# Outputs stage of a fused macaron block: normalisation moved into the projection's step, pipeline one step shorter, hand-over from the solver by copies and early loads

## The edit

In the outputs loop the normalisation of block n-1 now stands in step n-1's own turn: statistics at part 3, normalisation at part 4 (VectorE), high part ahead of the GELU of part 5 (ScalarE), rest and the two transposing DMAs in the same step. The projection's halves stand at parts 0 and 2 instead of 1 and 3. First and second feed-forward products work on blocks n-2 and n-3, so the loop has one step less (NBLOCK + 5). At the hand-over, ScalarE copies the last rows of the first 16 pairs straight to W and only the other three quarters go by DMA; VectorE copies the last part of the inverse diagonal; v and x of the first two blocks are loaded as soon as the other transfers have landed; the third and fourth quarter of q^T are loaded after those. Engines wait for the three row transfers ahead of the work of block 1. The arithmetic is unchanged.

```diff
--- before.py
+++ after.py
@@ -941,7 +941,10 @@
     nd_done = sem("minus_dinv_done")
     stored = sem("stored")
     e.rows_in = [stored] * 4 if first else [sem(f"last_rows_in{q}") for q in range(4)]
-    e.stored, e.all_stored = stored, 16 * 8 * NW
+    e.stored, e.all_stored = stored, 16 * (8 * NW if first else 8 * (NW - 1) + 2)
+    if not first:
+        e.late_q_in = sem("late_q_in")
+        e.last_d_done = last_d_done = sem("last_dinv_done")
 
     if first:
         w_in = sem("wqv_in")
@@ -1074,13 +1077,14 @@
         def keep_rows(r):
 
             what = "done" if first else "done right"
-            sp.wait_ge(emptied, fill_number[r + 1, what] + 1)
+            if first or r < NW - 1:
+                sp.wait_ge(emptied, fill_number[r + 1, what] + 1)
             if r == NW - 1:
-                sp.wait_ge(half_emptied, 1)
+                sp.wait_ge(half_emptied, 1 if first else 4)
             if not first:
 
                 sp.wait_ge(filled, fill_number[NW - 1, "panel right"] + 1)
-            for q in range(4):
+            for q in range(1 if not first and r == NW - 1 else 0, 4):
                 pairs = slice(NQ * q, NQ * (q + 1))
                 if first:
                     cols = slice(0, W * (r + 1))
@@ -1093,23 +1097,22 @@
         def fetch_q():
 
             sp.wait_ge(diag_done, NW - 1)
-            for g in range(4):
+            for g in range(2):
                 pairs = slice(NQ * g, NQ * (g + 1))
                 sp.dma_start(m.KK[:, pairs], m.qT[pairs].rearrange("n i j -> i n j")).then_inc(stored, 16)
 
         for r in range(NW + 1):
-            if r:
+            if r and (first or r < NW):
                 keep_d(r - 1)
                 if first and r < NW:
                     load_u(sp, r)
-            if r == NW and e.early is not None:
-                e.early(sp)
             if first and r:
                 keep_rows(r - 1)
             if not first and r == NW - 1:
                 fetch_q()
                 for k in range(NW - 1):
                     keep_rows(k)
+                e.early(sp)
             if not first and r == NW:
                 keep_rows(r - 1)
             if first and r < NW:
@@ -1124,11 +1127,8 @@
             sp.wait_ge(q_stored, 16 * NSTEP)
             for s in range(2):
                 sp.wait_ge(v_stored[s], 16 * NSTEP // 2)
-        if e.early is None:
+        if first:
             sp.wait_ge(stored, e.all_stored)
-            if not first:
-                for q in range(4):
-                    sp.wait_ge(e.rows_in[q], 16)
 
     def vector(v):
         links = [0]
@@ -1234,11 +1234,27 @@
         def empty_half():
 
             what = "done" if first else "done right"
+            if not first:
+
+                v.wait_ge(filled, fill_number[NW, what] + 4)
+                for b in range(4):
+                    v.wait_ge(emptied, fill_number[NW, what] + b + 1)
+                    pr = slice(4 * b, 4 * b + 4)
+                    nc.vector.tensor_copy(YR[NW - 1][:, pr], area(NW, what)[:, pr]).then_inc(half_emptied, 1)
+                return
             v.wait_ge(filled, fill_number[NW, what] + 1)
             for b in (2, 3):
                 pr = slice(4 * b, 4 * b + 4)
-                i = nc.vector.tensor_copy((Y if first else YR)[NW - 1][:, pr], area(NW, what)[:, pr])
+                i = nc.vector.tensor_copy(Y[NW - 1][:, pr], area(NW, what)[:, pr])
             i.then_inc(half_emptied, 1)
+
+        def last_d():
+
+            v.wait_ge(turned, NW)
+            for q in range(4):
+                i = nc.vector.tensor_copy(m.dinv[block_of(NW - 1), NQ * q:NQ * (q + 1)],
+                                          dT[NW - 1][rows_of(q), 0:NQ])
+            i.then_inc(last_d_done, 1)
 
         def times_q(r, which):
 
@@ -1260,6 +1276,9 @@
                     times_q(r, QV_OF[r][3:])
             elif first:
                 times_q(r, QV_OF[r])
+            else:
+                last_d()
+                e.early_vector(v)
         empty_half()
 
     def scalar(act):
@@ -1287,6 +1306,12 @@
 
         def empty(r, what):
             work = area(r, what)
+            if not first and r == NW:
+                for b in range(4):
+                    act.wait_ge(filled, fill_number[r, what] + b + 1)
+                    pr = slice(4 * b, 4 * b + 4)
+                    copy(m.W[block_of(NW - 1), pr], work[rows_of(0), pr]).then_inc(emptied, 1)
+                return
             act.wait_ge(filled, fill_number[r, what] + 1)
             for b in range(2 if r == NW else 4):
                 pr = slice(4 * b, 4 * b + 4)
@@ -1385,10 +1410,13 @@
             work = area(r, what)
             src = ZR if what == "done right" else Z
             cols = after(r) if what == "done" and not first else slice(0, P)
-            for p, q in tile_order():
+            for n, (p, q) in enumerate(tile_order()):
                 i = nc.tensor.matmul(work[rows_of(q), p, cols], T_of[(r - 1) % 2][rows_of(q), :, p], src[rows_of(q), p, cols],
                                      start=True, stop=True)
-            i.then_inc(filled, 1)
+                if not first and r == NW and n % NQ == NQ - 1:
+                    i.then_inc(filled, 1)
+            if first or r < NW:
+                i.then_inc(filled, 1)
 
         def inject(work, r, src, cols, dst, alone):
 
@@ -1557,7 +1585,7 @@
     if not first:
         e.works, e.panels, e.Z, e.ZR, e.Tt = works, panels, Z, ZR, Tt[1]
         e.inject_units = inject_units
-    e.emptied, e.half_emptied, e.all_emptied = emptied, half_emptied, len(fill_list)
+    e.emptied, e.half_emptied, e.all_emptied = emptied, half_emptied, len(fill_list) + 3
     e.sync, e.vector, e.scalar, e.tensor = sync, vector, scalar, tensor
     return e
 
@@ -1720,8 +1748,9 @@
 
     group = [P, GROUP, P]
 
-    v0, vd, zT, sc, oT, M = ([m.T[:, 8 * i + 4 * s:8 * i + 4 * s + 4] for s in range(2)] for i in range(6))
-    x = [m.T[:, 48 + 8 * s:56 + 8 * s].rearrange("p (t a) d -> p t (a d)", t=GROUP) for s in range(2)]
+    places = {"v0": (0, 4), "vd": (8, 48), "zT": (12, 52), "sc": (16, 56), "oT": (20, 60), "M": (24, 28)}
+    v0, vd, zT, sc, oT, M = ([m.T[:, at:at + 4] for at in places[y]] for y in ("v0", "vd", "zT", "sc", "oT", "M"))
+    x = [m.T[:, 32 + 8 * s:40 + 8 * s].rearrange("p (t a) d -> p t (a d)", t=GROUP) for s in range(2)]
     x2 = [c.R[:, 16 * s:16 * s + 16].rearrange("p (t a) d -> p t (a d)", t=GROUP) for s in range(2)]
     x2 += [e.panels[:, s, 2048:].rearrange("p (t d) -> p t d", t=BT) for s in range(2)]
     x2 += [e.Tt[:].rearrange("p r x -> p (r x)")[:, 0:BT * D].rearrange("p (t d) -> p t d", t=BT), sb("x5", [P, BT, D])[:]]
@@ -1763,7 +1792,7 @@
         sem(y) for y in ("bn_done", "stats_done", "ve_done", "rstd_done", "xn_done", "xh_done", "xl_done",
                          "x2_plus_bias", "h_done", "g_done", "hl_done", "y_done", "xo_done"))
 
-    NALL = NBLOCK + 6
+    NALL = NBLOCK + 5
 
     def on(n, what, *more):
 
@@ -1789,10 +1818,27 @@
     def early(sp):
 
         sp.wait_ge(e.stored, e.all_stored)
-        load_v(sp, 0)
+        for n in range(2):
+            load_v(sp, n)
         sp.dma_start(bv[:], a["bqkv"][2 * H:].partition_broadcast(P)).then_inc(bv_in, 16)
         sp.dma_start(bo[:], a["bo"].partition_broadcast(P)).then_inc(w_in, 16)
         sp.dma_start(wo[:], a["WoT"]).then_inc(w_in, 16)
+        for n in range(2):
+            load_x(sp, n)
+
+    def early_vector(v):
+        nc.vector.tensor_tensor(s_all[:], m.knorm[:], m.uq[:], ALU.mult).then_inc(s_done_all, 1)
+        v.wait_ge(s_done_all, 1)
+        v.wait_ge(e.last_d_done, 1)
+        v.wait_ge(e.stored, e.all_stored)
+        nc.vector.tensor_tensor(s_over_d[:], s_all[:], m.dinv[:], ALU.mult).then_inc(s_done_all, 1)
+        for s in range(2):
+            nc.vector.memset(M[s], 0.0).then_inc(s_done_all, 1)
+
+    def rows_moved(eng):
+
+        for q in range(1, 4):
+            eng.wait_ge(e.rows_in[q], 16)
 
     def sync(sp):
         def turn(n):
@@ -1807,17 +1853,15 @@
             sp.dma_start_transpose(xTl[s][:].rearrange("p t d x -> p (t d) x"),
                                    xl[:].rearrange("p t d -> p (t d)")).then_inc(turned[s], 16)
 
-        load_v(sp, 1)
-
-        for q in range(4):
-            sp.wait_ge(e.rows_in[q], 16)
-        load_x(sp, 0)
+        for g in range(2, 4):
+            pairs = slice(NQ * g, NQ * (g + 1))
+            sp.dma_start(m.KK[:, pairs], m.qT[pairs].rearrange("n i j -> i n j")).then_inc(e.late_q_in, 16)
         for n in range(NALL):
             if 0 < n < NBLOCK - 1:
                 load_v(sp, n + 1)
-            on(n - 2, turn)
-            if n < NBLOCK - 1:
+            if 0 < n < NBLOCK - 1:
                 load_x(sp, n + 1)
+            on(n - 1, turn)
 
     def gpsimd(pool):
         def scale_v(n):
@@ -1826,6 +1870,10 @@
             nc.gpsimd.tensor_tensor(v0[s], v0[s], bv[:].unsqueeze(1).to_broadcast(group), ALU.add
```

(61 more changed lines are left out.)

## The computation

```python
def _L0_attn_ref(x, Wq, bq, Wk, bk, Wv, bv, Wo, bo):
    Q, K, V = (einsum('btd,hd->bth', x, W) + b for W, b in ((Wq, bq), (Wk, bk), (Wv, bv)))
    A0 = eye(H) ; M0 = zeros(H, H)
    def step(carry, qkv):
        A, M = carry ; q, k, v = qkv
        s_t = sum(k * q) ; u = k / (norm(k) + EPS)
        Au = A @ u ; denom = 1 + sum(u * Au)
        A = A - outer(Au, Au) / denom
        M = M + outer(v, s_t * Au / denom)
        return (A, M), M @ q
    _, O = scan(step, (A0, M0), (Q, K, V))
    return einsum('bth,dh->btd', O, Wo) + bo

def _L0_ffn_ref(x, W1, b1, W2, b2):
    h = gelu(einsum('bsd,fd->bsf', x, _ternary(W1)) + b1, approximate=False)
    return einsum('bsf,df->bsd', h, _ternary(W2)) + b2

x = x + 0.5 * _L0_ffn_ref(_layernorm(x), W1, b1, W2, b2)
x = x + _L0_attn_ref(_layernorm(x), Wq, bq, Wk, bk, Wv, bv, Wo, bo)
x = x + 0.5 * _L0_ffn_ref(_layernorm(x), W1, b1, W2, b2)
```

## The kernel as it stood

| | us |
|---|---|
| time, median of 3 runs | 1056.12 (1053.6 to 1056.25) |
| the profiled execution's own time | 1052.63 |
| its span | 1050.9 |
| TensorE busy in the span | 921.8 (88%) |
| TensorE busy from 780 to 980 us | 200.0 of 200.0, granted clock 1.00 |
| solver's last pivot block turned on VectorE | starts at 704.67 |
| solver's last product on TensorE | 704.94 to 710.51 |
| transfers of the last rows to W | issued from 713.13, first use of W at 718.24 |
| last feed-forward product on TensorE ends | about 1047.0 |

### Profiler output for the unedited kernel

How to read it: one execution, slowest core, us unless ns; L and a number is a source line. 1 busy time by engine, 2 the same in 40 slices (tenths; PEclk the granted TensorE clock), 3 DMA queues, 4 the chain that set the end, 5 groups by cost and what they waited for, 6 DMA issues and landing times.

```text
span 1050.9 us, 28807 instructions
## 1 busy us (share of the span) xinstructions
PE 921.8 (88%) x11675; PEld 710.7 (68%) x11675; DVE 786.2 (75%) x2864; ACT 543.9 (52%) x1096; POOL 304.2 (29%) x256
## 2 busy tenths in 40 slices
PE   4799999999999696688997858855899999999998
PEld 1467777777786576576895645645677777777766
DVE  6778788887769999997697989683665665666663
ACT  5578787787855344123343321101565565665673
POOL 4354535454411000000000000004655455455340
PEclk9899999999999898789998858778999999999999
DMA  5344547646327562245500000555435244243241
GB/s 158 75 101 121 131 141 192 150 111 161 90 89 225 172 159 66 64 124 142 161 2 4 4 4 4 163 122 150 104 86 106 71 106 106 71 109 94 41 81 60
DMA packets 170887, 108.28 MB, mean 103 GB/s; under 512 B 79360, under 2 KB 163712, under 8 KB 170112
## 3 DMA queue, kind: packets, MB, share of 16 engines
q1 hardware_dynamic: 153856, 89.62, 34.5%
q10 hardware_dynamic: 16896, 16.78, 5.1%
HBM read 44.96 MB, written 37.75 MB: 79 GB/s over the span
## 4 chain that ended last, share of the span: by engine, by line
PE 35%; DVE 12%; issue 2%; DMA 2%; ACT 1%; SPq 0%; POOL 0%; DVEq 0%; ACTq 0%
PE ldl_work L2073 10%; PE ldl_work L2061 10%; DVE lane_matrix L1174 3%; DVE ldl_rank_one L1167 3%; PE ldl_work L2045 3%; PE ldl_work L2015 1%; PE ldl_work L2028 1%; PE ldl_work L2029 1%; PE ldl_work L2036 1%; PE ldl_work L1409 1%; DMA ldl_panels<-uT_scratch 1%; PE ldl_work L1655 1%; DVE ldl_odd_row L1156 1%; DVE lane_rows L1200 1%; DVE ldl_lane_dinv L1161 1%
## 5 line engine op out<-in xcount | busy, mean ns | idle before, releaser
L1826 POOL TENSOR_TENSOR T<-T,out_bv_rows 128x512 f32<-128x512 f32 x16 | 20.3, 1271 | 385.9 <-DMA out_bv_rows<-in_bqkv 381.0
L447 DVE TENSOR_TENSOR ffn_h_rest<-ffn_ps_h,ffn_h_high 128x512 f16<-128x512 f32 x128 | 86.5, 686 | 55.1 <-ACT ffn_ps_h L632 54.6
L631 ACT ACTIVATE ffn_h_high<-ffn_ps_h,b_columns 128x512 f16<-128x512 f32 x128 | 87.8, 686 | 65.1 <-PE ffn_ps_h L713 64.6
L727 PE MATMUL ffn_ps_y<-w_ternary,ffn_h_high 128*128 128x256 f16 x512 | 118.5, 274 | 0.0
L727 PE MATMUL ffn_ps_y<-w_ternary,ffn_h_rest 128*128 128x256 f16 x512 | 118.4, 273 | 0.0
L2073 PE MATMUL ldl_work<-w_ternary,ldl_panels 128*128 128x256 f16 x512 | 118.2, 273 | 0.0
L713 PE MATMUL ffn_ps_h<-ffn_xT_high,w_ternary 128*128 128x512 f16 x256 | 98.5, 385 | 10.4 <-DVE ffn_h_rest L447 10.3
L713 PE MATMUL ffn_ps_h<-ffn_xT_rest,w_ternary 128*128 128x512 f16 x256 | 98.3, 384 | 0.0
L2061 PE MATMUL ldl_work<-out_xT_high,w_ternary 128*128 128x512 f16 x256 | 97.0, 379 | 0.0
L2061 PE MATMUL ldl_work<-out_xT_rest,w_ternary 128*128 128x512 f16 x256 | 97.0, 379 | 0.0
L1974 ACT ACTIVATE ldl_work<-ldl_work,b_columns 128x512 f32<-128x512 f32 x128 | 84.1, 657 | 0.0
(11 more groups left out here) (220 smaller groups left out, 2351.5 us busy)
## 6 DMA issues: line engine op xcount, KB each, us to landing
ffn_x<-in_x SPq DMA_DIRECT2D x16, 512.0 KB, 4.4
x_scratch<-ffn_x_out ACTq DMA_DIRECT2D x16, 512.0 KB, 3.3
aT_scratch<-ffn_aT SPq DMA_DIRECT2D x16, 512.0 KB, 5.2
inv_aT<-aT_scratch SPq DMA_DIRECT2D x16, 512.0 KB, 5.0
T<-x_scratch SPq DMA_DIRECT2D x16, 512.0 KB, 3.9
uT_scratch<-ffn_uT SPq DMA_DIRECT2D x16, 256.0 KB, 5.3
inv_uT<-uT_scratch SPq DMA_DIRECT2D x16, 256.0 KB, 4.3
qT_scratch<-inv_qT SPq DMA_DIRECT2D x16, 256.0 KB, 3.6
```

Of the source, the lines that this page charges most:

```text
L447: nc.vector.tensor_tensor(hl[n % 2][:, f], ps_h[f % 3][:], hh[n % 2][:, f], ALU.subtract).then_inc(hl_done, 1)
L631: nc.scalar.activation(hh[n % 2][:, f], ps_h[f % 3][:], ACT.Gelu, bias=c.b1[:, f:f + 1])
L727: ins = nc.tensor.matmul(ps_y[t % 2][:], part[n % 2][:, f, t * P:(t + 1) * P], c.w2[:, f], start=(f == 0 and part is hh), stop=(f == FC - ...
```

## Forecast, written ahead of the run

TensorE was taken to bound the outputs, with the moved chain overrunning its step. Full steps 19.5, the step after the last attention 4 and hand-over with step exchange 5 made 28 us slower, 1083 us; range 1064 to 1092.

## Timing with the edit

Change in run time: +4.3%.

| | before | after |
|---|---|---|
| time, median | 1054.86 us (1051.12 to 1056.25) | 1098.06 us (1097.02 to 1099.76) |
| ratio of the runs | | 1.043, 95% interval 1.040 to 1.045 |
| span of the profiled execution | 1050.9 us | 1096.7 us |
| TensorE busy in the span | 921.8 us (88%) | 936.4 us (85%) |

The change makes the kernel 43 us slower between the medians, which is 4.1% of the time before. The two profiled spans differ by 45.8 us, and all of it lies in the outputs.

A forecast was written before the change was run, and what follows sets the result against it.

The forecast's parts named there:

- The bound, and that the change takes nothing from it: Outputs: TensorE bounds the kernel, steps of 19.63 us without idle time; the change takes no product away.
- The chain's length and place: Full steps: statistics at about 10.2 us, 11.1 more to transposed rows at 21.2; steps of 21.1 us, 19.5 lost.
- ScalarE's held GELUs and the late copy of o: Full steps: sixth GELU waits for normalised rows, so copy of o slips to about 18.7, TensorE's state product by 0.9 us.
- The hand-over: Solver to outputs: rows about 720, statistics about 729.5, first feed-forward product at 740.6 us against 745.7 before.
- The first step of the feed-forward: Behind the first feed-forward product: a chain-bound step of about 19.6 us, so the first full step starts at 760.2.
- The end of the loop: Step after the last attention: its shorter work of 15.7 us hides less of the chain, some 4 us lost.
- One full step more, one feed-forward step less: Outputs loop: one full step more, 19.6 us, against 13.9 less of feed-forward alone; about +5 us in sum.

## Afterwards

### Why the prediction was right in direction and too small in size

Forecast were 28 us more, 1083 us within 1064 to 1092; measured were 43 more, 1098.06 us. The mechanism, a chain that no longer fits its step, was right. What failed are terms of the sum: above all the hand-over, forecast 5 us sooner and measured 1 later, and the price of products behind a wait.

The main cause of the measured outcome: the chain statistics, reciprocal root, normalisation, high part, rest, transposing DMA takes 11.1 us and starts 10.35 us into a step, so its rows arrive nearly 21.5 us into the step, while TensorE's own work fills only 19.63 us. Before the change a whole step lay between; afterwards every full step lasts as long as the chain. This is shown by experiment: with the new loop order alone the kernel took 1094.9 us against 1050.7, with the new hand-over alone 1054.0; with the statistics started sooner, so that the normalisation came 1.06 us sooner, the step fell from 21.47 to 20.40 us and the time to 1083.2.

- **The bound, and that the change takes nothing from it.** Right. TensorE was without idle time in the steps before (200.0 us of 200), so the order of the loop could give back only time at its start and end.
- **The chain's length and place.** Right in kind, and 0.35 us a step short. Forecast were statistics at about 10.2 us and rows at 21.2; measured 10.35 and 21.47. Half of the gap is rounding: 10.2 and 11.1 make 21.3, and the sum took steps of 21.1. The other half is a reading: the fourth GELU was put at 7.45 us into a step of the kernel before, and in the trace it stands at 7.60 (866.13 less 858.53, where the step's first product starts). Over thirteen steps this is some 4.4 us.
- **ScalarE's held GELUs and the late copy of o.** Forecast was that they delay TensorE's state product. The wait is there, 0.86 us in each full step, as forecast (0.9). It is not a cost of its own: it lies inside the time that the chain takes anyway. With the fp16 high part moved behind the copy of o on ScalarE this wait vanished from the full steps, and the kernel got slower still, 1152.3 us.
- **The hand-over.** This is the largest step that failed. Forecast was the first feed-forward product at 740.6, 5 us sooner than before; it started at 746.7, 1.0 later. The estimate let the three row transfers land at about 720 us and left out that 1 MB of x now stood ahead of them in the queue. They landed at 725.3, about 11.9 us after their issue, and the statistics of block 0 started at 733.0 instead of the forecast 729.5. With v of block 2 loaded ahead of q^T the rows took 12.6 us; with the x loads moved behind the rows as well they took 5.7, and the first feed-forward product came 34.9 us after the solver's last pivot block instead of 41.4. A second wait was overlooked: in the program's order the reciprocal root of block 0 stands on GpSimd behind the scaling of block 2's v, which started at 732.8 when its load had landed. The chain from the statistics to the first product so took 13.7 us instead of 11.1. Loading that v sooner took away the wait but gained only 1.3 us, since the statistics then started later.
- **The first step of the feed-forward.** Forecast 19.6 us, measured 22.3, and the full step after it 23.2 instead of the 21.5 of the later ones. Mis-sized: the sum priced every product at full rate. TensorE had been idle from 734.5 to 741.8 and again for 2.8 us up to 746.66, and the granted clock from 742 to 752 was 0.50 to 0.51, half rate; products of 512 columns took 0.61 to 0.63 us instead of 0.38. Half rate lasted for the first 5.1 us of this step and the first 3.5 us of the next, and half of each, 2.6 and 1.7 us, is lost by it (an estimate from the two rates); that is nearly the whole difference in both. The Trainium skill (TensorE: Matmul & The Clock Gate, section "What's actually happening") states that the array's clock has two states, 1.2 and 2.4 GHz, set by how busy the array has been recently; the 0.50 and 1.00 here agree.
- **The end of the loop.** Forecast +4 us in the step behind the last attention, measured +4.6 (20.2 us instead of 15.6). Not forecast: behind the 4.3 us wait at its end the next step's products started at half rate, and what was left of the loop took 22.9 us instead of 21.5.
- **One full step more, one feed-forward step less.** Right: 19.6 against about 14. A pipeline that is one step shorter saves a cheap step at the end and has one more dear one, so even without any wait it had to start its full steps about 6 us sooner to break even.

In sum, 28 us were forecast and 45.8 measured between the two profiled spans (43 between the medians). About 9 of the missing 18 had piled up by the start of the full steps (768.9 instead of 760.2: late rows and GpSimd's order 6, half rate 3). Another 6 lie in the full steps (1.7 of them half rate), 2 in the end (the step behind the last attention was 4.6 us longer instead of 4, and 1.4 us are lost behind it, where the products again start at half rate), and 1 is rounding: the prediction's own terms make nearly 29. All have one sign: the sum priced transfers as if they had the queue to themselves, engines as if they took work in any order, and products at full rate after a wait. The range, which ended at 1092, left no room for these together.

The Trainium skill (DMA: Bandwidth & Descriptors, section "Rules for kernel authors") advises to issue a DMA early, compute, and wait on its semaphore late. The transposes here show the price of the opposite: the second one took 3.1 us from issue to landing in the median of the full steps, free while a step lay between, and on the path once the wait stood at the end of the same step.

### What to carry to other kernels

Before a stage of a software pipeline is taken out, lay its whole chain, DMA landing included, from its earliest start in the step, and compare its end with the step's length: what exceeds it is paid in every step, while the saved step is paid once. A load that is issued early is not free if the next transfer in the same queue is the one that engines wait for; order the queue by who waits first. And where TensorE is the engine that bounds the kernel, price the first work after a long wait at half rate; in all of these traces the products behind a wait of 3.7 us or more in the outputs ran so from their start or from within 0.3 us of it.

### What the runs showed of the hardware that was not expected

- Waits of 0.9 and 0.5 us in each step of 21.5 us left TensorE's granted clock at 1.00 over 257 us. With the high part moved behind the copy of o, each step had one wait of 3.7 to 4.0 us, and behind it the clock was at 0.50 (products of 0.61 us instead of 0.38). The statistics so came 1.5 and 2.5 us later in turn, a cost on top of the longer chain.
- Three row transfers of 256 KB took 5.7 us from the first issue to the last landing with about 0.8 MB of loads issued just ahead of them, and 12.6 us with 1 MB of x more ahead. At the 213 GB/s that the core's DMA engines moved from 709 to 726 us in that kernel, 1 MB is some 5 us (an estimate); what made up the other 2 us was not isolated.
